# Keys turned to columns two chunks at a time, with a fourth slot for keys in token layout

**Profile.** The page is one execution under the profiler, slowest core; times in us unless marked ns, Lnnn a source line. Parts: engine busy times, 40 slices in busy tenths (PEclk is TensorE's granted clock), DMA queues, the critical chain, the costliest instruction groups (busy, mean ns, idle before and its releaser), DMA issues.

```text
span 182.1 us, 3859 instructions; the slowest of 8 cores (180.9 to 182.1 us)
## 1 busy us (share of the span) xinstructions
PE 175.5 (96%) x1562; PEld 137.1 (75%) x1562; DVE 120.5 (66%) x336; ACT 92.9 (51%) x144; POOL 40.0 (22%) x45
## 2 busy tenths in 40 slices
PE   7999999999999999999999999999999898999994
PEld 7688876587777898998989887788788763327993
DVE  0576887699989996848954075965776568796000
ACT  2574565288975679762862434742787700002220
POOL 0007987748940160000410020001000002000000
DMA  5999999500000392989706999009555558000000
GB/s 133 231 291 329 331 321 225 145 4 5 0 0 0 76 308 81 281 276 286 245 8 182 298 280 354 17 0 250 98 158 155 150 148 247 36 4 0 0 4 13
DMA packets 16786, 27.17 MB, mean 149 GB/s; under 512 B 863, under 2 KB 12049, under 8 KB 16386
## 3 DMA queue, kind: packets, MB, share of 16 engines
q1 hardware_dynamic: 16266, 26.59, 50.3%
q10 hardware_dynamic: 504, 0.35, 0.9%
HBM read 26.88 MB, written 0.06 MB: 148 GB/s over the span
## 4 chain that ended last, share of the span: by engine, by line
PE 80%; DVE 10%; ACT 7%; issue 2%; POOL 0%; DVEq 0%; ACTq 0%
PE psum L708 11%; PE psum L811 10%; PE psum L758 7%; PE psum L1091 6%; PE psum L1065 6%; PE psum L824 5%; PE psum L992 4%; PE psum L772 4%; PE psum L888 3%; PE psum L902 3%; PE psum L690 3%; PE psum L1006 3%; PE psum L841 2%; PE psum L731 2%; PE psum L720 2%
## 5 line engine op out<-in xcount | busy, mean ns | idle before, releaser
L811 PE MATMUL psum<-probsT,v 125*128 125x224 f32 x96 | 22.7, 363 | 0.1
L460 POOL TENSOR_TENSOR k_r<-k_var,minus_half 125x4 f32<-125x4 f32 x12 | 14.1, 1174 | 19.9 <-DVE k_var L1192 19.8
L811 PEld LDWEIGHTS psum<-probsT,v 125*128 125x128 f32 x96 | 16.3, 190 | 1.7 <-issue 0.9
L758 PE MATMUL psum<-kT_hi_lo,qT_hi 128*112 128x500 f32 x48 | 17.0, 405 | 0.2 <-DVE s_max L1236 0.2
L584 ACT COPY probsT<-psum 125x448 f32<-125x448 f32 x17 | 9.0, 531 | 15.5 <-PE psum L824 15.5
L708 PE MATMUL psum<-w_hi,ctx_hi 128*125 128x512 f32 x40 | 16.7, 418 | 0.0
L1236 DVE CUSTOM_DVE_ANT_0 probs<-psum,mask 112x500 f32<-112x500 f32 x24 | 15.8, 673 | 1.3 <-issue 1.3
L708 PE MATMUL psum<-w_lo,ctx_hi 128*125 128x512 f32 x40 | 15.8, 395 | 0.0
L708 PE MATMUL psum<-w_hi,ctx_lo 128*125 128x512 f32 x40 | 15.8, 394 | 0.0
L660 ACT ACTIVATE p<-psum,m_exp_bias,m_exp_scale 125x896 f32<-125x896 f32 (+1 forms) x13 | 13.2, 1041 | 2.8 <-PE psum L992 2.6
L824 PEld LDWEIGHTS psum<-ident,probs 112*125 112x125 f32 x96 | 14.0, 189 | 0.5
(11 more groups left out here) (239 smaller groups left out, 385.0 us busy)
## 6 DMA issues: line engine op xcount, KB each, us to landing
e_w<-in_e_w SPq DMA_DIRECT2D x10, 512.0 KB, 5.2
e_w<-in_e_w SPq DMA_DIRECT2D x6, 768.0 KB, 11.9
wq<-in_L_Wq SPq DMA_DIRECT2D x1, 2048.0 KB, 15.7
wo<-in_L_Wo SPq DMA_DIRECT2D x4, 512.0 KB, 7.2
e_b<-in_e_b SPq DMA_DIRECT2D x2, 748.0 KB, 8.9
e_w<-in_e_w SPq DMA_DIRECT2D x2, 640.0 KB, 12.0
ctx_raw<-in_ctxT SPq DMA_DIRECT2D x5, 250.0 KB, 8.8
w_raw<-in_w_kv SPq DMA_DIRECT2D x4, 256.0 KB, 6.1
```

What stands on the lines that cost most here:

```text
L460: pool.tensor_tensor(r, kvar[:, c % SLOTS, :], mhalf[:CH, 0:NKV], ALU.pow).then_inc(kr_ready, 1)
L758: mm = pe.matmul(ps[m % 3][:TT, 0:SB], qq[:, 2 * u:2 * u + 2, :].rearrange("p h s -> p (h s)"), kT[:, u // 2, part, n * SB:(n + 1) * SB], ...
L811: mm = pe.matmul(ps[6 + gk % 2][:, 0:QG], V[:CH, c, gk * HD:(gk + 1) * HD], pT[:, r % 2, cc, :], start=c == 0, stop=c == NC - 1)
```

**Old kernel.**

- median of 3 runs: 183.84 us (183.71 to 183.91)
- the profiled execution: 183.84 us; span of its slowest core 182.1 us
- spans of the 8 cores: 180.9 to 182.1 us
- busy: TensorE (PE): 175.5 us, 96% of the span
- weight loads of TensorE (PEld): 137.1 us, 75%
- VectorE (DVE): 120.5 us, 66%
- ScalarE (ACT): 92.9 us, 51%
- GpSimd (POOL): 40.0 us, 22%
- the chain that ended last: PE 80%, DVE 10%, ACT 7%, issue 2%

**Computes.**

```python
x = x + tanh(g_xattn[0]) * L0_xattn(layernorm(x), ctx)      # the part that the change touches
x = x + tanh(g_ffn[0])   * L0_ffn(layernorm(x))             # ternary weights, Hadamard transform
x = x + tanh(g_xattn[1]) * L1_xattn(layernorm(x), ctx, mask)
x = x + tanh(g_ffn[1])   * L1_ffn(layernorm(x))             # 2 shared and 32 routed experts, top 6

def L0_xattn(hidden, ctx):             # hidden 8x56x256, ctx 8x1500x256
    q = rmsnorm((hidden @ Wq + bq) in 16 heads of 128) * qn_w
    k = rmsnorm((ctx @ Wk + bk) in 4 heads of 128) * kn_w
    v = (ctx @ Wv + bv) in 4 heads of 128
    scores = q @ k.T / sqrt(128) + mask        # each head of k and v serves 4 heads of q
    return softmax(scores) @ v @ Wo
```

**Modification.**

`SLOTS` goes from three to four; the fourth slot lies in the area that later holds the transposed probabilities. TensorE transposes nothing in odd turns but the last; in the even turns 4, 6, 8 and 10 it transposes chunks c - 4 and c - 3 one behind the other, and chunk 8 in turn 11. The bias of chunk c waits for the transpose of chunk c - 4. ScalarE's `keys_high` and VectorE's `keys_low` move by one turn: VectorE takes the low part of chunk c - 5 in turn c, after the bias of chunk c, and two low parts (7 and 8) behind its loop, ahead of the low part of the queries. `keys_to_columns`, with its waits, is as it was but for the slot's name.

```diff
-SLOTS = 3
+SLOTS = 4
...
-        ktok = at("k_tok", WQ + 512, [SLOTS, NKV * HD])
+        ktok = [at(f"k_tok_{n}", WQ + 512 * (n + 1), [NKV * HD])[:CH, :] for n in range(SLOTS - 1)]
...
-        pT = sb("probsT", [CH, 2, 2, QG])
+        at = area("area_pT", 2 * 2 * QG)
+        pT = at("probsT", 0, [2, 2, QG])[:CH]
+        ktok.append(at("k_tok_last", 0, [NKV * HD])[:CH, :])
...
             for c in range(NC - SLOTS, NC):
                 keys_high(c)
-                if c < NC - 1:
+                if NC - 3 <= c < NC - 1:
                     values_out(c)
...
             for c in range(2, NC):
                 project(0, c)
-                if c >= SLOTS:
+                if c >= SLOTS and c % 2 == 0:
                     keys_to_columns(c - SLOTS)
+                    keys_to_columns(c - SLOTS + 1)
+                elif c == NC - 1:
+                    keys_to_columns(NC - SLOTS)
                 for v in VALUES_AT.get(c, ()):
                     project(1, v)
...
                 if c >= SLOTS:
 
                     dve.wait_ge(kt_done, c - SLOTS + 1)
-                dve.tensor_tensor(ktok[:CH, c % SLOTS, :], ps[c % 2][:CH, :], bk[:CH, :], ALU.add).then_inc(k_biased, 1)
+                dve.tensor_tensor(ktok[c % SLOTS], ps[c % 2][:CH, :], bk[:CH, :], ALU.add).then_inc(k_biased, 1)
...
                 if c == 1:
                     bias_keys(2)
-                elif c >= SLOTS:
+                elif c >= 3:
                     bias_keys(c)
                 if c > SLOTS:
                     keys_low(c - SLOTS - 1)
...
-            keys_low(NC - SLOTS - 1)
+            keys_low(NC - 5)
+            keys_low(NC - 4)
             for k in range(2):
                 dve.wait_ge(qt_hi, k + 1)
...
-            keys_low(NC - SLOTS)
+            keys_low(NC - 3)
...
             dve.wait_ge(mask_in, 16)
-            keys_low(NC - SLOTS + 1)
+            keys_low(NC - 2)
             mask_scores(0)
             keys_low(NC - 1)
```

More of the change, by code:

```diff
@@ L461, in _ @@
                 pool.wait_ge(kr_ready, c + 1)
-                k = ktok[:CH, c % SLOTS, :].rearrange("p (g d) -> p g d", g=NKV)
+                k = ktok[c % SLOTS].rearrange("p (g d) -> p g d", g=NKV)
                 pool.tensor_tensor(k, k, r.unsqueeze(2).broadcast_to([CH, NKV, HD]), ALU.mult).then_inc(k_scaled, 1)
@@ L545, in _ @@
                     act.wait_ge(k_summed, c - 1)
-                act.activation(ksq[:CH, c % 2, :], ktok[:CH, c % SLOTS, :], ACT.Square).then_inc(k_squared, 1)
+                act.activation(ksq[:CH, c % 2, :], ktok[c % SLOTS], ACT.Square).then_inc(k_squared, 1)
                 if c in (1, 3, 5, 7):
@@ L719, in keys_to_columns @@
                 for gk in range(NKV):
-                    mm = pe.transpose(ps[4 + c % 2][:, gk * CH:(gk + 1) * CH], ktok[:CH, c % SLOTS, gk * HD:(gk + 1) * HD],
+                    mm = pe.transpose(ps[4 + c % 2][:, gk * CH:(gk + 1) * CH], ktok[c % SLOTS][:, gk * HD:(gk + 1) * HD],
                                       ident[:CH, :CH])
```

**Outcome.** Run time went up by 4.4%.

The changed kernel takes 191.86 us (median of 4 runs, 191.76 to 192.09) against 183.78 us for the kernel before (4 runs, 183.53 to 183.91). The ratio is 1.0444, with a 95% interval of 1.0431 to 1.0457: slower by 8.1 us. The forecast was slower, at 189.2 us; the time lies 0.86 us above the range of 187.2 to 191.0.

What follows compares the result with a forecast made beforehand. The prediction took TensorE to set the pace, busy all 30.00 us from 16 to 46 us. Its terms, 1.7 + 1.4 + 1.4 + 1.0 + 0.3 - 0.3 = 5.5 us, gave 189.2 us, range 187.2 to 191.0.

Steps and rivals of the forecast that it cites:

- the mechanism in turns 8, 10 and 11: Second transpose waits for a low part behind a bias, itself held by the first transpose or, in turn 11, by projection.
- The step that failed first: TensorE's new waits for low parts in turns 6, 8, 10 and 11, with two small terms: 5.5 us in sum.
- Turn 6 was put at 1.7 us: Between the pair's transposes in turn 6, TensorE waits 1.7 us, as VectorE was late there even before.
- the cycle's price: TensorE's wait within a pair: bias and low part, 0.69 and 0.67 us, ended after 1.28 us, 1.4 with hand-overs.
- Turns 8 and 10 were put at 1.4 us each: Between a pair's transposes TensorE waits 1.4 us per turn for VectorE's bias and low part, hand-overs included.
- Turn 11 was put at 1.0 us net: Ahead of chunk 8 TensorE waits 1.4 us, of which 0.43 us waited for the turned queries is taken back.
- Two small terms: Pairing saves some 0.3 us of projection-transpose changes; chunk 8's low part ahead of the queries' costs some 0.3 us before scores.
- The rival that fell: VectorE runs ahead before turn 6, low parts are ready, only saved changes remain: 183.4 us; faster by over 0.2%: 0.05.

**Why the kernel became slower, and by more than was forecast.**

**The main cause.** TensorE projects 1500 context tokens in twelve chunks and transposes the keys of each; a transpose needs its PSUM bank emptied by VectorE's low part of the chunk two before. Turned two at a time, the second transpose of a pair needs a low part that VectorE takes only in the same turn, behind a bias that waits for the pair's first transpose; in turn 11, where chunk 8 is turned alone, the low part stands behind a bias that waits for the projection. TensorE waits 7.0 us in five places between 25 and 54 us, where it waited for no low part before. The longest of these waits lowers its clock on four to seven of the eight cores, which costs the slowest core 1.1 us more. With the high parts of a pair both taken in its own turn, its low parts both in the next, behind the bias, and chunk 8 turned behind the queries, all else of the change kept, the kernel took 184.93 us in place of 191.86 us; with one chunk transposed per turn and the four slots kept, 184.56 us. The kernel before took 183.8 us. The waits and the clock together are thus at least 6.9 of the 8.1 us.

**The direction was right, and the mechanism in turns 8, 10 and 11.** The prediction named the bias that waits for the pair's first transpose and the low part behind it. In turn 8 the timeline shows it link by link: transpose at 38.86 us, bias at 39.56, low part from 40.16 to 40.83, second transpose at 40.98. In turn 10 VectorE stands idle 0.74 us ahead of the bias for the same reason, and in turn 11 1.46 us for the projection, as forecast. With only the bias and the low part swapped in each of VectorE's turns, the wait of turn 8 vanished. The Trainium skill (page "TensorE: Matmul & The Clock Gate", section "Architectural detail: the array is 16× 32×32, not 1× 128×128") says that VectorE takes its queue strictly in order. The trace agrees: in turn 8 the high part that the low part needs was out by 36.21 us, VectorE stood idle from 38.2 to 39.56, and the low part started at 40.16 all the same, behind the bias.

**The step that failed first: the waits were mis-sized, 5.5 us forecast.** By the starts of instructions, which leave out the modelled ends, TensorE lost 0.48 and 2.34 us in turn 6, 1.69 us in turn 8, 1.69 us in turn 10 and 1.63 us in turn 11. (In turn 8, for one: four transposes take 0.43 us from 38.86, so the next could start at 39.29; it started at 40.98.) That is 7.83 us. Against it stand waits of the kernel before that are gone: by the same count 0.59 us for the queries, and 0.08 and 0.12 us ahead of two transposes (at 23.22 and 42.31). That leaves 7.0 us net where 5.5 were forecast. (The forecast's sum on top of 183.84 us gives 189.3, not 189.2.) The terms were these:

- Turn 6 was put at 1.7 us and lost 2.82. The prediction saw VectorE late there, but added only 0.3 us to the cycle's price. The rows of the kernel before give 2.3 us, as an estimate: its bias at 27.76 us and a low part end 1.28 us later, the second transpose follows 0.15 us behind, and could have started at 26.91. The other 0.5 us came since TensorE, with no transpose in turn 5, was ready for the pair 1.83 us ahead of VectorE's bias (25.25 against 27.08), where it had been 1.28 us (26.48 against 27.76). The bias started straight behind other work of VectorE, so the wait for the first transpose isn't what holds in this turn: with the low part ahead of the bias the wait was 2.65 us, as the swap left a hole of 0.70 us on VectorE.
- Turns 8 and 10 were put at 1.4 us each and lost 1.69. A bias and a low part take 1.27 us (39.56 to 40.83), as forecast; the hand-overs between the engines come to 0.4 us (39.29 to 39.56 and 40.83 to 40.98) and not 0.1.
- Turn 11 was put at 1.0 us net and lost 1.04 (1.63 less 0.59).

**The step that was missing: TensorE's clock, 1.1 us.** The prediction priced idle time as idle time alone. After the wait of 2.15 us in turn 6 five of eight cores of the profiled execution worked for about 3.5 us at the lower of the two levels, 1.2 GHz, with matmuls 0.43 us apart in place of 0.23 us. The slowest core decides, so it is enough that some cores are hit; in the other timed runs four to seven were. With that wait filled by 9 matmuls of no use, and the second transpose no earlier, every core of the profiled execution showed clock 1.00, and the kernel took 190.75 us, which lies within the forecast range. The Trainium skill (the same page, section "Part 1: The HAM clock gate (the "warmup" mystery)") says that the clock has two levels, 1.2 and 2.4 GHz, set by how busy TensorE has lately been. The trace agrees: the dip came behind the longest wait, and when another edit moved the longest wait to turn 11 (2.73 us), the clock in the 3.5 us behind it was 0.51.

**Two small terms, forecast to cancel, are both near nothing.** The pairing was to save 0.3 us of changes between projection and transposes. But the pair that ran through took 1.09 us from its first transpose to the second projection matmul behind it (18.81 to 19.90), two single groups would take twice 0.66 us less one matmul interval of 0.23 us, which is 1.09 us as well. There is nothing to save: behind a group the second projection matmul comes 0.09 us later than elsewhere (0.32 against 0.23), but the first comes as much sooner (0.34 us behind the transposes, which take 0.43). And the 0.3 us expected ahead of the scores did not come: from the turned queries to the first scores it is 4.50 us before and 4.52 us after.

**The rival that fell.** That VectorE, with one low part fewer ahead of turn 6, would run ahead, and only the saved changes remain, fell on two counts. VectorE gained nothing by the low part that it no longer takes in turn 4. Its timeline before the change:

```profile
21.80 0.69 DVE L1173 TENSOR_TENSOR k_tok<-psum,bk 125x512 f32<-125x512 f32 x1
...
24.67 0.40 DVE L1137 TENSOR_SCALAR xn<-x,mv,rstd 64x256 f32<-64x256 f32 x1 [0.51 <-POOL rstd L449]
25.00 0.68 DVE L1173 TENSOR_TENSOR k_tok<-psum,bk 125x512 f32<-125x512 f32 x1
```

and after it:

```profile
21.12 0.69 DVE L1178 TENSOR_TENSOR k_tok<-psum,bk 125x512 f32<-125x512 f32 x1
22.51 0.69 DVE L1195 TENSOR_REDUCE k_ss<-k_sq 125x4 f32<-125x512 f32 x1 [0.70 <-ACT k_sq L548]
```

From the bias of turn 4 to that of turn 5 it takes 3.20 us in both kernels (21.80 to 25.00; 21.12 to 24.32): where the low part stood, it now waits 0.70 us for ScalarE's square. The wait of 0.51 us for GpSimd's inverse root is in both. And in turn 8, where VectorE did have 1.40 us to spare, it could not use them, as its next operation was the bias that waits for the pair's first transpose.

**What stays open.** The two repaired kernels are still 0.8 and 1.1 us slower than the kernel before. Both show 0.5 us of waits for low parts; the rest was not traced. How much of the wait of turn 11 goes by the new place of chunk 8 alone was not run. Why only some cores lower their clock after the same wait is not shown. That the wait of turn 6 shrinks if the layer norm's work is moved out of VectorE's way was not tried.

**What to carry to other kernels.**

When an engine is to do two things back to back that it did one per turn, look at what frees the second one's buffer, and where that stands in the in-order program of the engine that frees it: an operation behind one that waits for the first of the pair closes a cycle, and an extra input slot does nothing for the two output banks. Before such an operation is moved ahead, see what it fills: here the low part covered a wait of 0.70 us for another engine, and moving it left a hole in nearly every turn. And price a wait of a few microseconds on TensorE with the clock that may follow, above all where the slowest of eight cores sets the time.

**What the runs showed of the hardware that was not expected.**

- A single wait of 2.15 us (the next longest was 1.53 us) on an otherwise busy TensorE was followed by some 3.5 us at the lower clock level, and only on part of the cores: core 2 and core 7 had the same wait, and granted clocks of 1.00 and 0.66 from 29 to 34 us. Nor did it come at the same moment everywhere: on core 3 the four transposes right behind the wait already took 1.07 us in place of 0.62, while core 7 slowed only at the projection matmul of 29.65 us, 1.15 us after it resumed at 28.50.
- 9 matmuls of 128x128 on ones in float32 leave 18 records and take 2.18 us, one record each 0.11 us. Put into a wait they cost nothing and gave 1.1 us back; twice as many cost 1.9 us more than they filled.
